# Two normalising products of a graph network kernel, moved from VectorE to ScalarE

## The edit

The reciprocal of layer 2's norm and of the last norm stays on VectorE, as `n2i` and `n3i`, where `n2x` and `n3x` stood in its order. The product becomes eight ScalarE copies, one for each graph, each scaled by a column of the reciprocals. ScalarE's new steps stand behind `n3r` and `e2:2` in its order; nothing else changes place.

```diff
 SCALAR_ORDER = """
     e0:2@-1 n3q@-3 e0:3@-1 e0:4@-1 e0:5@-1 e0:6@-1 mts@-1 e0:7@-1 pre:1@-1 ys:0@-1 ysb@0 pb@0 b3e@-2 n3r@-3
-    ys:1@-1 adj@0 n0q@-1 xs@0 kn@0 n0r@-1 qo@0 rp@0 b1e@-1 pm@0 up@0 n1q@-1 c2e:0@-2 pl@0 n1r@-1 k1@0 xh@-1
-    c2e:1@-2 dtc@0 xm@-1 ac@0 pre:0@3 xl@-1 y2e@-2 e2:0@-1 n2q@-2 e2:1@-1 n2r@-2 e2:2@-1 vt@0 e2:3@-1 sd@0
+    n3x@-3 ys:1@-1 adj@0 n0q@-1 xs@0 kn@0 n0r@-1 qo@0 rp@0 b1e@-1 pm@0 up@0 n1q@-1 c2e:0@-2 pl@0 n1r@-1 k1@0 xh@-1
+    c2e:1@-2 dtc@0 xm@-1 ac@0 pre:0@3 xl@-1 y2e@-2 e2:0@-1 n2q@-2 e2:1@-1 n2r@-2 e2:2@-1 n2x@-2 vt@0 e2:3@-1 sd@0
     k2@0 xr@-2 e0:0@0 z3e@-2 e0:1@0 sg@0"""
 VECTOR_ORDER = """
...
-    so:43-44@-2 so:40-43@-2 P@0 so:44-47@-2 tr:1@-1 zf:0@-1 so:47-66@-2 n3x@-3 wg:0@-2 pre:0@0 zf:1@-1 nb@0
+    so:43-44@-2 so:40-43@-2 P@0 so:44-47@-2 tr:1@-1 zf:0@-1 so:47-66@-2 n3i@-3 wg:0@-2 pre:0@0 zf:1@-1 nb@0
...
-    h2:8-11@-1 em@0 h0:7-9@0 z2@-2 h0:9-12@0 me@0 n2d@-2 pre:5@-1 h0:12-13@0 we@0 pre:4@0 n2x@-2 cm@1
+    h2:8-11@-1 em@0 h0:7-9@0 z2@-2 h0:9-12@0 me@0 n2d@-2 pre:5@-1 h0:12-13@0 we@0 pre:4@0 n2i@-2 cm@1
     so:0-24@-1 pre:6@-2"""
...
+            def normed(t, dst, ready, signal):
+                act.wait_ge(s[ready], given(t))
+                for g in range(G):
+                    last = A(dst[:, g, :], zB[:, g, :], ACT.Copy, scale=stB[:, 2, g:g + 1])
+                last.then_inc(s[signal], 1)
+
+            def n2x(t):
+                before(act, "z3_ps", t)
+                before(act, "xr", t)
+                normed(t, x3, "rs2", "x3")
+
+            def n3x(t):
+                act.wait_ge(rows_ok, 2)
+                if t.n:
+                    act.wait_ge(stored, 16 * G * t.n)
+                normed(t, xo, "rs3", "xo")
...
-            def n2x(t):
-                before(dve, "z3_ps", t)
-                before(dve, "xr", t)
-                norm(t, x3[:, :, :], zB, stB, "sd2", "x3")
+            def inverse(t, rooted, signal):
+                dve.wait_ge(s[rooted], given(t))
+                V.reciprocal(stB[:, 2, :], stB[:, 1, :]).then_inc(s[signal], 1)
+
+            def n2i(t):
+                inverse(t, "sd2", "rs2")
...
-            def n3x(t):
-                dve.wait_ge(rows_ok, 2)
-                if t.n:
-                    dve.wait_ge(stored, 16 * G * t.n)
-                norm(t, xo[:, :, :], zB, stB, "sd3", "xo")
+            def n3i(t):
+                inverse(t, "sd3", "rs3")
```

More of the change, by code:

```diff
@@ L342, in adj_kernel @@
             yl_ps ys zf sq0 rd0 sd0 x1 ax_ps AxT z1_ps z1 sq1 rd1 sd1 x2 xT2_ps xT2 xh xd1 xm xd2 parts2
-            hot2 g2_ps slot2 w_ps weighed o2T hT_ps hT y2_ps y2s z2 sq2 rd2 sd2 x3 z3_ps xr z3s z3 sq3 rd3 sd3 xo
+            hot2 g2_ps slot2 w_ps weighed o2T hT_ps hT y2_ps y2s z2 sq2 rd2 sd2 rs2 rs3 x3 z3_ps xr z3s z3 sq3 rd3 sd3 xo
             pick row_ps below below_ps gen_ps gmax gagg agT_ps cntN chain_dve chain_pool chain_act""".split()
@@ L986, in scalar_steps @@
             return dict(ysb=ysb, pb=pb, adj=adj, kn=kn, k1=k1, dtc=dtc, vt=vt, k2=k2, sg=sg, xs=xs, qo=qo, pm=pm, pl=pl, rp=rp_, up=up_, ys=ys_, y2e=y2e, z3e=z3e, xr=xr_, xm=xm, xl=xl, ac=ac,
-                        sd=sd, mts=mts, e0=e0, e2=e2, n0q=n0q, n0r=n0r, n1q=n1q, n1r=n1r, n2q=n2q, n2r=n2r, n3q=n3q,
+                        sd=sd, mts=mts, e0=e0, e2=e2, n0q=n0q, n0r=n0r, n1q=n1q, n1r=n1r, n2q=n2q, n2r=n2r, n2x=n2x, n3x=n3x, n3q=n3q,
                         n3r=n3r, b1e=b1e, b3e=b3e, xh=xh, c2e=c2e)
@@ L1645, in vector_steps @@
                         ng=ng, me=me, we=we, tr=tr, zf=zf_, r1=r1, r2=r2, n0d=n0d, n0x=n0x, z1=z1_, n1d=n1d, n1x=n1x, so=so,
-                        wg=wg, ag=ag, z2=z2_, n2d=n2d, n2x=n2x, z3=z3_, n3d=n3d, n3x=n3x, general0=general0,
+                        wg=wg, ag=ag, z2=z2_, n2d=n2d, n2i=n2i, z3=z3_, n3d=n3d, n3i=n3i, general0=general0,
                         general2=general2, check_counts=check_counts)
@@ L1665, in adj_kernel @@
             "scalar": """pb ysb adj kn:0 k1 dtc:0 kn:1 dtc:1 kn:2 dtc:2 kn:3 dtc:3 vt k2 sg xs qo pm pl rp up ac sd mts
-                ys:0 ys:1 n0q n0r b1e n1q n1r b3e xh xm xl c2e:0 c2e:1 y2e n2q n2r xr z3e n3q n3r""",
+                ys:0 ys:1 n0q n0r b1e n1q n1r b3e xh xm xl c2e:0 c2e:1 y2e n2q n2r n2x xr z3e n3q n3r n3x""",
             "gpsimd": "sk:0 se sk:1 sk:2 sk:3 sc",
             "vector": """cm gt P nb:0 mp rw dr:0 nb:1 dr:1 nb:2 dr:2 nb:3 dr:3 ng me we general0 zf:0 zf:1
-                n0d n0x z1 n1d n1x r1 r2 general2 z2 n2d n2x z3 n3d n3x""",
+                n0d n0x z1 n1d n1x r1 r2 general2 z2 n2d n2i z3 n3d n3i""",
         }
```

## What the kernel has to compute

```python
def _layernorm(x, axis=-1, eps=1e-05):
    m = jnp.mean(x, axis=axis, keepdims=True)
    v = jnp.var(x, axis=axis, keepdims=True)
    return (x - m) / jnp.sqrt(v + eps)
...
x = _layernorm(x + _L0_gnn_ref(x, adj, ...))   # PNA: mean, max, min, std over neighbours
x = _layernorm(x + _L1_gnn_ref(x, adj, ...))   # adj @ (x W) + bias
x = _layernorm(x + _L2_gnn_ref(x, adj, nodemask, ...))   # weighted quantiles of neighbours, then an MLP
x = _layernorm(x + _L3_gnn_ref(x, adj))   # (adj + I) @ x over its row sums
```

## The kernel as it stood

| What | Value |
|---|---|
| median of 3 timed runs | 621.03 us (616.45 to 621.21) |
| profiled execution: span from first to last instruction | 614.3 us (its own device time is not recorded) |
| VectorE (DVE) busy | 513.0 us, 84% of the span |
| TensorE (PE) busy | 470.8 us, 77% |
| ScalarE (ACT) busy | 370.9 us, 60% |
| GpSimd (POOL) busy | 103.5 us, 17% |
| mean granted TensorE clock | 0.896 |

### Profiler output for the unedited kernel

How to read it: one execution, slowest core, us unless ns; L and a number is a source line. 1 busy time by engine, 2 the same in 40 slices (tenths; PEclk the granted TensorE clock), 3 DMA queues, 4 the chain that set the end, 5 groups by cost and what they waited for, 6 DMA issues and landing times.

```text
span 614.3 us, 10460 instructions
## 1 busy us (share of the span) xinstructions
PE 470.8 (77%) x3419; PEld 310.6 (51%) x3419; DVE 513.0 (84%) x1504; ACT 370.9 (60%) x990; POOL 103.5 (17%) x186
## 2 busy tenths in 40 slices
PE   2576977998899889988989899889898986831520
PEld 2442664466555655666557556655575544420320
DVE  3988729899999999999999899999998999689120
ACT  0374676655985598559864985598649952540230
POOL 5400010301000330042004200330042004003122
PEclk9976997699999999999998999999989997875555
DMA  8500020002000200020003000200000000000000
GB/s 303 194 1 1 2 86 1 1 2 86 2 2 1 97 8 2 1 99 7 2 0 100 6 1 2 98 8 1 1 14 6 2 1 14 5 0 9 9 6 15
DMA packets 6717, 18.31 MB, mean 30 GB/s; under 512 B 1792, under 2 KB 1920, under 8 KB 6144
## 3 DMA queue, kind: packets, MB, share of 16 engines
q1 hardware_dynamic: 4608, 15.48, 7.2%
q0 software_dynamic: 2048, 2.10, 1.1%
HBM read 15.48 MB, written 2.10 MB: 29 GB/s over the span
## 4 chain that ended last, share of the span: by engine, by line
issue 63%; POOL 14%; DVE 9%; PE 7%; ACT 4%; POOLq 0%; DVEq 0%; ACTq 0%
POOL out_dram L1099 10%; PE ring L442 3%; DVE hot L1479 2%; PE pna L445 2%; DVE slot L1479 2%; DVE deg L1143 1%; PE pna L442 1%; ACT m L839 1%; DVE slot L1404 1%; ACT QQ L887 1%; PE ring L445 1%; PE ring L655 1%; ACT wv L863 1%; POOL skp L1085 0%; POOL skp L1088 0%
## 5 line engine op out<-in xcount | busy, mean ns | idle before, releaser
L442 PE MATMUL ring<-hot,parts 128*128 128x328 bf16 (+3 forms) x768 | 139.8, 358 | 0.0
L1099 POOL DMA_INDIRECT out_dram<-xo,idx x64 | 63.9, 998 | 369.7 <-DVE xo L1445 352.7
L912 ACT ACTIVATE slot<-ring 128x512 f32<-128x512 f32 (+1 forms) x128 | 62.5, 525 | 30.4 <-PE ring L442 27.0
L442 PEld LDWEIGHTS ring<-hot,parts 128*128 128x128 bf16 (+1 forms) x768 | 55.4, 107 | 40.6 <-issue 4.3
L863 ACT ACTIVATE wv<-pna,rowP 128x64 f32<-128x64 f32 x128 | 27.9, 329 | 64.0 <-PE pna L442 64.0
L445 PE MATMUL ring<-emp,rowsel 112*128 112x512 bf16 (+1 forms) x128 | 45.5, 355 | 14.4 <-ACT slot L912 11.8
L1404 DVE TENSOR_TENSOR slot<-slot 128x128 f32<-128x128 f32 (+2 forms) x144 | 52.8, 420 | 1.9 <-ACT slot L912 0.2
L1479 DVE TENSOR_TENSOR hot<-slot 128x64 f32<-128x64 f32 (+5 forms) x136 | 49.2, 391 | 5.4 <-ACT slot L921 4.9
L1479 DVE TENSOR_TENSOR slot<-slot 128x64 f32<-128x64 f32 (+5 forms) x136 | 49.9, 396 | 0.0
L921 ACT ACTIVATE slot<-ring 128x384 f32<-128x384 f32 x64 | 32.7, 512 | 19.3 <-PE ring L442 18.9
L445 PE MATMUL ring<-sgnT,delta 32*128 32x512 bf16 (+2 forms) x48 | 17.2, 359 | 26.6 <-DVE slot L1492 23.3
(11 more groups left out here) (281 smaller groups left out, 1114.0 us busy)
## 6 DMA issues: line engine op xcount, KB each, us to landing
Cc<-adj_cols_dram SPq DMA_DIRECT2D x8, 512.0 KB, 3.8
R<-adj_rows_dram SPq DMA_DIRECT2D x8, 512.0 KB, 4.8
slot<-adj_rows_dram SPq DMA_DIRECT2D x4, 1024.0 KB, 12.4
xn<-x_nat_dram SPq DMA_DIRECT2D x8, 256.0 KB
out_dram<-xo,idx POOLq DMA_INDIRECT x64
weights<-wpack_dram SPq DMA_DIRECT2D x1, 608.5 KB, 8.2
biasr<-wrows_dram SPq DMA_DIRECT2D x1, 128.0 KB, 9.4
own_loop<-adj_diag_dram SPq DMA_DIRECT2D x1, 32.0 KB, 15.1
```

The source lines that it names most:

```text
L442: return mm(*a, start=False, stop=True, skip_group_check=True, **k)
L912: A(slot0[:, g, lo:hi], PG[ring["g0", t.n, 2 * g + j][0]][:, 0:hi - lo], ACT.Copy).then_inc(s["slot0"], 1)
L1099: nc.gpsimd.indirect_dma_start(out=out, out_offset=bass.IndirectOffsetOnAxis(ap=idx[t.n % ROWKEEP][:, g:g + 1], axis=0), in_=xo[:, g, :], ...
```

## A guess before measuring

VectorE, issuing almost without a gap, was taken to set the pace with ScalarE's fixed-order hand-overs. 7 x 2.5 + 6 x 1.9 = 29 us, with the drain 31 us less a little, gave 650 us, range 636 to 661 us.

## Measured

The kernel now needs 7.0% more time.

With the change the kernel takes 662.92 us (median of 4 runs, 658.93 to 667.83), against 618.74 us (4 runs) for the kernel before: a ratio of 1.0699, with a 95% interval of 1.0621 to 1.0778. It is about 44 us slower. The profiled execution took 660.61 us; its span is 658.7 us, 44.4 us more than the 614.3 us of before. The median lies just above the range that was forecast. Medians and ratios in this text are of fast runs, so that two runs of the experiments, of 652.47 and 664.61 us, each more than 1.5% above the fastest of its kernel, are left out.

The account below looks back on a forecast made before the run.

Parts of the forecast that it names:

- the copies make each of the two hand-overs 2.5 us late: Layer 2's and last norm's sites: copies ahead delay the sort and the second half of wv by about 2.5 us each.
- met seven times for layer 2 and six for the last norm: Moved product and hand-over meet in seven iterations for layer 2, six for the last norm: 7 x 2.5 + 6 x 1.9.
- the forecast's 17.5 us: Layer 2's site, where the sort begins: some 2.5 us late in each of seven iterations.
- eight copies take 1.9 us: ScalarE at both sites: the eight scaled copies after each reciprocal were counted at 1.9 us.
- the drain adds about 2 us: Pipeline's drain: each copy group replaces a product on a bare chain, adding about 1 us for each of two or three.
- the term of the last norm's site: Second half of wv: 2.5 us late, counted as 1.9 for slack before later PE results, in six iterations.
- 31 us less a little, as waits elsewhere shrink: Closing sum over the kernel: 29 us from both sites plus the drain makes 31 us, slightly reduced by shrinking waits.
- The rival named in the forecast: Copies fit ScalarE's waits, VectorE alone sets the pace, sixteen 0.6 us products go: 611 us; faster by over 1%, chance 0.04.

## Looking back

### Why the prediction missed its range though its mechanism held

The forecast was 650 us, in a range of 636 to 661 us; the kernel took 662.9 us. That is 44 us more than before, where some 29 us were expected (from 621 us, the time then known, to 650).

**The main cause: eight copies per norm, put ahead of two hand-overs in ScalarE's fixed order.** At each of these two sites the copies wait for VectorE's reciprocal, and the data that VectorE needs next stand behind them: slot2, with which the sort begins, and the second half of wv, the buffer that `ys` writes. VectorE now waits 27.9 us for slot2 (4.9 us before) and 27.6 us for wv (9.8 us before). Laid side by side by the starts in VectorE's timeline, the seven stretches with the beginning of the sort are 16.9 us longer, and the six from the last norm's reciprocal to the second half of wv 14.2 us: 31 of the 44 us of span. That it is the place, and not the work, was shown by a run with the same copies behind those hand-overs and the output transfers behind the next turn's skip factors: with 400.7 us of ScalarE work, hardly less than the 402.6 us of the change, it took 627.1 us, 0.9% over the kernel before. That the transfers' new place alone would speed up the kernel before was not tried, but neither VectorE nor TensorE waits there for GpSimd after the start.

**Step by step.** That the copies make each of the two hand-overs 2.5 us late: right. The stretch from reciprocal to wv went from 1.43 to 3.96 us, and the sort began 4.05 us after its reciprocal, not 1.63 us. That this is met seven times for layer 2 and six for the last norm: right, and for layer 2 the forecast's 17.5 us stand against the measured 16.9. That eight copies take 1.9 us: right, 344.88 to 346.80 us, and one copy takes 332 ns at the median. The Trainium skill's page "ScalarE: Activation LUTs", in its section "What ACT_TABLE_LOAD costs", gives 186 ns plus 0.833 ns for each column, and 93 ns for a scale taken from memory; an estimate for 64 columns by that page is 332 ns, and the trace agrees. That the drain adds about 2 us: right in size, the two spans grow apart by 1.9 us once iteration 8's sort has begun.

**The step that failed** is the term of the last norm's site: "slack before later PE results may return part, so I count 1.9", and with it the closing "31 us less a little, as waits elsewhere shrink". That is, of the 2.5 us by which wv comes late, a part was to be won back behind it. But 2.5 us came in each of five turns and 1.6 us in the sixth (14.2 us, where 11.4 were counted), nothing was won back, and more was lost behind it. From the second half of wv to the variance's last step, the five turns took 26.38 us on average before and 27.80 us after: 7.1 us in all. Iteration 8 lost 4.0 us more between the second half of wv and layer 2's reciprocal. The forecast took waits for TensorE as slack that a stall would fill. But the stall leaves TensorE idle too (3.51 us in one turn), and just behind it the granted clock fell to half: in the 12 us behind it was 0.72 on average in four turns and 0.57 in one, where before it was 1.00 in three turns of five. Eight products of 128x128 took 1.92 us in place of 1.05. The Trainium skill's page "TensorE: Matmul & The Clock Gate", section "HAM oscillation — how this bites in real kernels", describes the same for waits on DMA, each of which sends TensorE back to half clock, so that the next piece of work starts cold; the trace agrees, for a wait on another engine, with those 0.72. In a run of the changed kernel in which TensorE was given products of no use in both stalls, the clock stayed at 1.00 in the 12 us behind, the stretch was back at 26.13 us, and the time at 653.3 us. So the 7.1 us lost in the five turns are the clock's.

The cause of iteration 8's 4.0 us is open. They go with the clock as well, 0.59 in place of 0.77, but the stall for wv is not shown to be their cause: with only layer 2's product moved, and wv not late, the same stretch took 26.4 us at 0.59, and with the products of no use it took 27.0 us at 0.55.

The accounts close, in us of span: 16.9 and 14.2 at the two sites, 7.1 and 4.0 behind them, 1.9 in the drain and 0.3 before the first copies are 44.4.

**A smaller slip** was the choice of the turn. The rows were read from a single turn of the kernel before, in which the stretch from the second half of wv to the variance took 27.1 us at a clock of 0.86; three of the five turns took 25.9 us at 1.00. In that one turn the loss behind the site is only 0.48 us; in the other four it is 1.1 to 2.1 us.

**The rival named in the forecast**, copies that fit into ScalarE's waits and a time of 611 us, did not come about even with the copies, and the output transfers, in the best places tried here: 627.1 us. VectorE was 8.5 us less busy there (504.5 us), but waited 13.5 us for slot2 instead of 4.9, and 8.2 us for TensorE at one step instead of 4.4.

**What stays open.** The copies' places were tried in one pair behind the hand-overs; whether another order beats the kernel before was not tried. With everything moved behind, 1.2 us a turn remain ahead of wv; the waits there can be read, but no run takes them away one by one. What the products of no use gave back is uncertain in size: 8.3 us in the five turns and 9.6 us of span, between single profiled executions (1.3 us of the 9.6 were there before the first such product ran); the ratios of the timed runs, 1.0699 and 1.0514, make it 11.5 us, with intervals of 0.7% (4 us) on either. The kernel before was profiled with a span of 614.3 us, and had 613.8 to 621.8 us in 14 other executions, so the accounts in span may be some us too large.

### What to carry to other kernels

With a fixed order on each engine, moved work costs what stands behind it there, not what its own busy time says: look up which engine waits for the very next step, and what the moved step itself waits for. Then follow the result to its other readers. Here the same copies behind the hand-overs held up GpSimd's transfers, these the skip factors, and these VectorE; only when that was mended too did the cost go. And price a new stall in the pipeline with the granted clock behind it, in several turns and not in one: a matrix engine that is made to wait may soon run at half speed, as here, so that a stall doesn't get back slack but costs some more.

### What the runs showed of the hardware that was not expected

TensorE's granted clock fell to half not in the stall but just behind it: at 1.00 up to 350 us, 0.50 from 351 to 357 us, after an idle stretch from 346.1 to 349.6 us, with TensorE back at work for all of those 6 us. Half is the lower of its two levels, 1.2 GHz in place of 2.4. In the kernel with the copies behind the hand-overs it stayed at 0.50 from 354 to 372 us, after four microseconds of which TensorE was busy for 2.4, and although the records, whose ends are modelled, show it busy for every one of those 18 us. A busy TensorE in the records does not vouch for a full clock. In the kernel before, too, the same stretch of the turn was at 0.86 in two turns of five and at 1.00 in three, with the same instructions in the same order; with the lower clock the stretch up to the variance took 1.2 us more (27.1 against 25.9 us). What set off the fall in those two turns is open: in the 8 us ahead of the first of them TensorE was never idle for more than 0.5 us at a time.
